# One loop for the leaf norm and the gated scan, batch by batch, in place of two stages

## The chip, the cores and the metric

The kernel runs on one core of a Trainium2 chip. The metric is the device time of one execution in microseconds (us). Its engines are named as in the profile: PE (TensorE matmul; PEld is its weight load), DVE (VectorE), ACT (ScalarE), POOL (GpSimd) and SP (SyncE, which here only issues DMAs).

## The reference

Sixteen sequences of 256 tokens with 128 features go through four parts, each followed by a layer norm over the features: a causal attention, a routed feed-forward (every token goes through a binary tree to one of 256 small leaves), a gated scan, and six layers of local attention. The change concerns the end of the second part, the whole third and the start of the fourth:

```
x = layernorm(x + y + leaf_ff(y))                 # end of the second part: y is what its attention left
g, v, d = x @ Wg.T + bg, x @ Wv.T + bv, x @ Wd.T + bd
u = sigmoid(g) * tanh(v);  a = 0.001 + 0.998 * sigmoid(d)
h[t] = a[t] * h[t-1] + u[t]                       # along the tokens of a sequence
x = layernorm(x + h)
for layer in range(6): x = local_attention_and_ffn(x, Wqkv[layer], ...)
```

## The kernel before

The activations lie transposed in SBUF: 128 features on the partitions, 16 x 256 tokens along the free axis, in a tensor X with padding between sequences. The stages follow one another, each in a block of its own: all engines meet at the end of a block, its semaphores are cleared (L28), and the next block begins. Within a block every engine runs its own list of instructions in the order written, and semaphores tie the lists together. The work of the two stages that concern us is cut into eight batches (NB) of two sequences, that is 512 columns or four tiles of 128 tokens.

The **leaf norm** is `add_and_norm` with `leaf` set (L1549, called at L1731). POOL gathers the 4096 leaf rows from DRAM in 32 indirect DMAs (`gather_rows`, L1400), a semaphore for each quarter (PARTS = 4, so two batches). Meanwhile DVE adds X into the running sum b_XN (`presummed`, L1675). Then, for batch b: PE turns four tiles of gathered rows (`turned`, L1596), DVE adds them (`summed`, L1683), PE forms the mean over features by a product with a matrix of 1/128 (L1603), DVE subtracts it (`centre`, L1690), ACT squares (L1641), PE sums the squares into one column for each tile (`var`, L1610), ACT takes the root (L1647), DVE inverts it (L1696), PE spreads it over the partitions (`spread`, L1619), and DVE scales into X (L1700). All PSUM tiles are doubled, and each engine's list is skewed: in step i PE does `turned(i)`, `mean(i-1)`, `var(i-3)` and `spread(i-4)`, so that four batches are under way at once.

The **gated scan** is `gated_scan` (L1789). For batch b: PE makes three products of X with the gate weights into a ring of five PSUM banks (L1835), ACT applies sigmoid, tanh and sigmoid (L1881), DVE makes u and a (L1925, L1926), runs the recurrence in two scans (L1933) and adds X (L1938); then comes the same norm as above, with the square on POOL (L1905), the result in X0 (L1956) and a copy back to X by POOL (L1911). It is skewed too:

```
            for i in range(NB + 4):
                if i < NB:
                    gates(i)
                if 1 <= i < NB + 1:
                    mean(i - 1)
                if 3 <= i < NB + 3:
                    var(i - 3)
                if i >= 4:
                    spread(i - 4)
```

In this block SP also fetches the first layer's projection weights, 1536 KB, into d_W_whole (L1824).

The **layer stage** is `local_attention_layers` (L1994). SP first issues five loads of constants (L2191 to L2195), then waits for the weights' semaphore, passes it on (`load_projections`, L2200) and issues the scales (L2206). DVE waits for all five constants and then splits the weights, chunk by chunk, into high and low parts (`split_weights`, L2779 to L2783), which PE's first product needs (L2284). From there on the layers run as a pipeline over 192 tiles to the end of the kernel, where a last `add_and_norm` (tag "o") follows.

Of the kernel before, what the change touches and what calls it, by code (L numbers as in the profile page):

```python
# [1548 lines left out]
def add_and_norm(nc, dram, X, Y, tag, ident, leaf=None, out=None, s_out=None):  # L1549

    with ExitStack() as ctx:
# [13 lines left out]
        names = "memset_done turned presum r_ready mean_done xc_ready xsq_ready var_done std_ready rstd_ready spread_done x_ready".split()  # L1565
        s = {n: ctx.enter_context(nc.semaphore(f"{tag}_{n}")) for n in names}
        ctx.callback(clear_semaphores, nc, s)
        if leaf is not None:
            F, f_dram, pos, f_arrived = leaf
            ps_f = ctx.enter_context(nc.psum_tensor(f"{tag}_f", [128, 2, 512], F32))  # L1570
# [8 lines left out]
        @block.sync  # L1579
        def _(sp):  # L1580
            if out is not None:
                for b in range(NB):
                    sp.wait_ge(s["x_ready"], b + 1)
                    sp.dma_start(out.rearrange("d (b t) -> d b t", t=T)[:, BATCH * b:BATCH * b + BATCH, :], pair(b)).then_inc(s_out, 16)
                sp.wait_ge(s_out, 16 * NB)

        @block.tensor
        def _(pe):
            pe.wait_ge(s["memset_done"], 2)

            def turned(b):
                pe.wait_ge(f_arrived[b * PARTS // NB], 16 * NT // PARTS)
                if b >= 2:
                    pe.wait_ge(s["r_ready"], b - 1)
                for t in range(BTILES):
                    mm = nc.tensor.transpose(ps_f[:, b % 2, 128 * t:128 * t + 128], F[:, BTILES * b + t, :], ident[:])  # L1596
                mm.then_inc(s["turned"], 1)
# [25 lines left out]
            for i in range(NB + 4):  # L1623
                if leaf is not None and i < NB:
                    turned(i)
                if 1 <= i < NB + 1:
                    mean(i - 1)
                if 3 <= i < NB + 3:
# [3 lines that stand above are left out]
# [23 lines left out]
        @block.gpsimd  # L1655
        def _(pool):
            nc.gpsimd.memset(eps[:], 1e-5).then_inc(s["memset_done"], 1)  # L1657
            nc.gpsimd.memset(mean_w[:], 1.0 / D).then_inc(s["memset_done"], 1)  # L1658
            if leaf is not None:
                gather_rows(nc, F, f_dram, pos, 0, f_arrived)  # L1660
                for part in range(PARTS):
                    pool.wait_ge(f_arrived[part], 16 * NT // PARTS)
            else:
                for b in range(NB):
                    if b >= 3:
                        pool.wait_ge(s["mean_done"], b - 2)
                        pool.wait_ge(s["xc_ready"], b - 2)
                    nc.gpsimd.tensor_tensor(flat(r[:, b % 3, :]), pair(b), flat(Y[:, BT * b:BT * b + BT]), ALU.add)\  # L1668
                        .then_inc(s["r_ready"], 1)

        @block.vector
        def _(dve):
            def presummed(b):
                part = flat(Y[:, BT * b:BT * b + BT])
                nc.vector.tensor_tensor(part, part, pair(b), ALU.add).then_inc(s["presum"], 1)  # L1675

            def summed(b):
                dve.wait_ge(s["turned"], b + 1)
                dve.wait_ge(s["presum"], b + 1)
                if b >= 3:  # L1680
                    dve.wait_ge(s["mean_done"], b - 2)
                    dve.wait_ge(s["xc_ready"], b - 2)
                nc.vector.tensor_tensor(r[:, b % 3, :], Y[:, BT * b:BT * b + BT], ps_f[:, b % 2, :], ALU.add).then_inc(s["r_ready"], 1)  # L1683

# [17 lines left out]
            if leaf is not None:  # L1702
                for b in range(NB):
                    presummed(b)
            for i in range(NB + 4):
                if leaf is not None and i < NB:
                    summed(i)
# [8 lines left out]
def fast_feedforward_block(nc, dram, X, rows_dram, out_dram, scattered, gathered, arrived, bias_dram, ident):  # L1716

    with ExitStack() as ctx:
        XN = ctx.enter_context(nc.sbuf_tensor("b_XN", [128, SEQS * T], F32))
# [11 lines left out]
        add_and_norm(nc, dram, X, XN, "l", ident, leaf=(Q, out_dram[0], pos, arrived[1]))  # L1731
# [54 lines left out]
GATE_BANKS = 5  # L1786


def gated_scan(nc, dram, X, X0, W_whole, s_w, ident, W, bias):  # L1789

    with ExitStack() as ctx:
# [4 lines left out]
        eps = sb("eps", [128, 1])  # L1796
        gate = sb("gate", [128, 2, 3, BT])
# [4 lines left out]
        xc = sb("xc", [128, 4, BT])  # L1802
        xsq = sb("xsq", [128, 3, BT])
        std = sb("std", [128, 2, BTILES])
        rstd = sb("rstd", [128, 2, BTILES])
        ps = ctx.enter_context(nc.psum_tensor("c_gates", [128, GATE_BANKS, 512], F32))
        ps_mean = ctx.enter_context(nc.psum_tensor("c_mean", [128, 512], F32))
        ps_var = ctx.enter_context(nc.psum_tensor("c_var", [128, 512], F32))
        ps_rstd = ctx.enter_context(nc.psum_tensor("c_spread", [128, 512], F32))
        names = """memset_done gates_done gate_ready u_ready a_ready h_ready r_ready mean_done xc_ready  # L1810
# [11 lines left out]
        @block.sync  # L1822
        def _(sp):
            sp.dma_start(W_whole[:], dram["Wqkv"][0]).then_inc(s_w, 16)  # L1824

        @block.tensor
        def _(pe):
            pe.wait_ge(s["memset_done"], 2)

            def gates(b):  # L1830
                for n in range(3):
# [3 lines left out]
                    nc.tensor.matmul(ps[:, job % GATE_BANKS, :], W[:, n, :], pair(b), start=True, stop=True).then_inc(s["gates_done"], 1)  # L1835
# [7 lines left out]
            def var(b):  # L1843
                pe.wait_ge(s["xsq_ready"], b + 1)
                if b >= 1:
                    pe.wait_ge(s["std_ready"], b)
                for t in range(BTILES):
                    mm = nc.tensor.matmul(ps_var[:, t:t + 1], xsq[:, b % 3, 128 * t:128 * t + 128], mean_w[:, 0:1], start=True, stop=True)
# [11 lines left out]
            for i in range(NB + 4):  # L1860
                if i < NB:
                    gates(i)
                if 1 <= i < NB + 1:
                    mean(i - 1)
                if 3 <= i < NB + 3:
                    var(i - 3)
                if i >= 4:
                    spread(i - 4)

        @block.scalar  # L1870
        def _(act):
            act.wait_ge(s["memset_done"], 2)

            def gates(b):
# [3 lines left out]
                for n in range(3):  # L1878
                    job = 3 * b + n
                    act.wait_ge(s["gates_done"], job + 1)  # L1880
                    nc.scalar.activation(gate[:, b % 2, n, :], ps[:, job % GATE_BANKS, :], (ACT.Sigmoid, ACT.Tanh, ACT.Sigmoid)[n],  # L1881
                                         bias=bias[:, n:n + 1]).then_inc(s["gate_ready"], 1)

            def deviation(b):
# [3 lines left out]
                nc.scalar.activation(std[:, b % 2, :], ps_var[:, 0:BTILES], ACT.Sqrt, bias=eps[:, 0:1]).then_inc(s["std_ready"], 1)  # L1888

            for i in range(NB + 3):  # L1890
                if i < NB:
                    gates(i)
                if i >= 3:
                    deviation(i - 3)

        @block.gpsimd
        def _(pool):
            nc.gpsimd.memset(eps[:], 1e-5).then_inc(s["memset_done"], 1)
            nc.gpsimd.memset(mean_w[:], 1.0 / 128).then_inc(s["memset_done"], 1)

            def squared(b):
                pool.wait_ge(s["xc_ready"], b + 1)
# [1120 lines left out]
```

## Time and profile before

| | us |
|---|---|
| median of three runs (4414.6 to 4422.17) | 4416.63 |
| the profiled execution | 4420.1 |
| its span in the profile | 4418.2 |
| leaf norm, from POOL's first gather to the last X | 1144.5 to 1201.8 |
| gated scan, from its first product to POOL's last copy | 1202.9 to 1261.9 |
| layer stage, from SP's first issue | 1262.8 |

Times within the execution count from the start of the span. In a row of the timeline the first number is the start, the second the duration of the one instruction, or of the merged run of several (x4); the bracket at the end is how long the engine had been idle before, and what ended that. The table of windows gives for a stretch each engine's busy time and instruction count, the granted clock of PE (1.00 is 2.4 GHz, 0.50 is 1.2 GHz), the share of the DMA engines and what they moved. Matmuls are pipelined and their ends are modelled, so PE's rows overlap a little.

### The profile page before, as it was taken

To read this page: it belongs to the slowest core of one execution; us is meant where nothing else is said; L and a number is where in the kernel's file an instruction comes from. 1 tells how busy PE (TensorE), PEld (TensorE's weight loads), DVE (VectorE), ACT (ScalarE), POOL (GpSimd) and SP (SyncE) were. 2 spreads that over 40 slices of the span, in tenths; PEclk is the share of its full clock that TensorE was granted. 3 is DMA by queue.
4 is the path that set the end of the run, shared out by engine and by line. 5 is a ranking of instruction groups with operands and counts; after the bars stand their busy time and mean duration, and the time that the engine had idled before them with its cause. 6 is when DMAs were issued, how large, how long until landed. Compare 5 with 4: busy or idle time off the path is not lost. (4 is left out here: it accounts for less than half of the span.)

```text
span 4418.2 us, 193006 instructions
## 1 busy us (share of the span) xinstructions
PE 3980.9 (90%) x73408; PEld 3300.9 (75%) x73409; DVE 3452.6 (78%) x6394; ACT 3385.6 (77%) x6255; POOL 2758.9 (62%) x3194
## 2 busy tenths in 40 slices
PE   6888878974678999999999999999999999999997
PEld 3444445753457888888888888888887888888886
DVE  5566546533377899999999999999899999999994
ACT  5767534543347899899989999899998999899995
POOL 3333227633346777677767777677776777677772
PEclk8989898997879999999999999999999999999999
DMA  4000034622212111211112111221112111121111
GB/s 163 1 0 0 0 116 140 225 74 83 68 36 53 45 49 46 61 49 46 46 46 70 46 45 46 56 56 49 46 45 64 47 47 50 54 56 45 46 46 40
DMA packets 141379, 254.22 MB, mean 58 GB/s; under 512 B 33984, under 2 KB 56640, under 8 KB 136640
## 3 DMA queue, kind: packets, MB, share of 16 engines
q1 hardware_dynamic: 133088, 235.11, 18.4%
q0 software_dynamic: 8192, 17.84, 1.4%
q8 instruction: 56, 0.92, 0.1%
q14 instruction: 43, 0.35, 0.0%
HBM read 70.38 MB, written 44.04 MB: 26 GB/s over the span
## 5 line engine op out<-in xcount | busy, mean ns | idle before, releaser
L2714 POOL TENSOR_TENSOR d_rc<-d_rc,d_rs 128x512 f32<-128x512 f32 x768 | 967.7, 1281 | 314.9 <-DVE d_rs L2797 277.2
L2724 POOL TENSOR_TENSOR d_rc<-d_rc,d_inv 128x1024 f32<-128x1024 f32 x384 | 723.0, 1903 | 127.2 <-DVE d_inv L2818 127.1
L2531 ACT ACTIVATE d_sq<-d_pair 128x512 f32<-128x512 f32 x768 | 454.8, 592 | 236.3 <-DVE d_rs L2797 139.5
L2284 PE MATMUL d_pair<-d_W_high,d_xs_high 128*128 128x512 f32 x1152 | 523.3, 454 | 94.9 <-issue 41.4
L2797 DVE TENSOR_TENSOR d_rc<-d_pair,d_rot 128x512 f32<-128x512 f32 x768 | 524.2, 683 | 15.4 <-ACT d_sq L2531 9.5
L2797 DVE TENSOR_TENSOR d_rs<-d_pair,d_rot 128x512 f32<-128x512 f32 x768 | 521.9, 680 | 0.0
L2284 PE MATMUL d_pair<-d_W_low,d_xs_high 128*128 128x512 f32 x1152 | 462.4, 401 | 0.0
L2284 PE MATMUL d_pair<-d_W_high,d_xs_low 128*128 128x512 f32 x1152 | 460.9, 400 | 0.0
L2807 DVE TENSOR_REDUCE d_ss<-d_sq 128x16 f32<-128x1024 f32 x384 | 448.1, 1208 | 0.0
L2825 DVE TENSOR_REDUCE d_mx<-d_pair 128x16 f32<-128x1024 f32 x192 | 234.8, 1223 | 217.4 <-PE d_pair L2370 217.4
L2431 PEld LDWEIGHTS d_pair<-d_OT,d_Wo 128*128 128x128 f32 x3072 | 372.9, 192 | 18.2 <-issue 1.5
L2431 PE MATMUL d_pair<-d_OT,d_Wo 128*128 128x128 f32 x3072 | 374.6, 275 | 0.9 <-issue 0.8
L2328 PE MATMUL d_pair<-d_ident,d_rc 128*128 128x128 f32 x3072 | 367.3, 273 | 1.0 <-ACT d_sq L2531 1.0
L2284 PEld LDWEIGHTS d_pair<-d_W_high,d_xs_high 128*128 128x128 f32 x1152 | 221.3, 192 | 185.2 <-issue 153.2
L2328 PEld LDWEIGHTS d_pair<-d_ident,d_rc 128*128 128x128 f32 x3072 | 341.6, 141 | 2.1 <-issue 1.7
L2403 PE MATMUL d_pair<-d_VW,d_PT 64*32 64x64 f32 x18432 | 281.8, 225 | 17.7 <-issue 17.7
L2370 PEld LDWEIGHTS d_pair<-d_KT,d_QT 64*32 64x32 f32 x24576 | 254.6, 105 | 50.9 <-issue 50.9
L2370 PE MATMUL d_pair<-d_KT,d_QT 64*32 64x64 f32 x24576 | 286.3, 225 | 6.8 <-issue 6.8
L2403 PE MATMUL d_pair<-d_V,d_PT 64*32 64x64 f32 x6144 | 283.9, 226 | 2.0 <-issue 2.0
L2403 PEld LDWEIGHTS d_pair<-d_VW,d_PT 64*32 64x32 f32 x18432 | 255.1, 105 | 23.0 <-issue 15.0
L2594 ACT ACTIVATE d_OT<-d_pair 128x1024 f32<-128x1024 f32 x192 | 197.4, 1028 | 86.3 <-PE d_pair L2328 86.3
L2284 PEld LDWEIGHTS d_pair<-d_W_high,d_xs_low 128*128 128x128 f32 x1152 | 220.8, 192 | 53.2
(400 smaller groups left out, 10401.9 us busy)
## 6 DMA issues: line engine op xcount, KB each, us to landing
d_VW<-d_V SPq DMA_DIRECT2D x768, 128.0 KB, 2.4
d_VW<-d_V SPq DMA_DIRECT2D x576, 64.0 KB, 2.0
leaf_rows<-a_zeros SPq DMA_DIRECT2D x12, 1152.0 KB, 14.6
q_xrow<-leaf_rows SPq DMA_DIRECT2D x24, 576.0 KB
leaf_out<-q_yrow SPq DMA_DIRECT2D x24, 512.0 KB
d_W_whole<-Wqkv_dram SPq DMA_DIRECT2D x7, 1536.0 KB, 6.2
f_xrow<-leaf_rows SPq DMA_DIRECT2D x8, 576.0 KB, 3.6
b_table<-q_w_dram SPq DMA_DIRECT2D x4, 1024.0 KB, 8.6
```

The lines of the kernel that those rows point to most:

```text
L2284: mm = nc.tensor.matmul(target, x_part[:, t.par, :], w_part[:, c, :], start=n == 0, stop=n == 2)
L2328: mm = nc.tensor.transpose(ps[:, hp // 4, (hp % 4) * 128:(hp % 4) * 128 + 128], source(hp), ident[:])
L2370: mm = nc.tensor.matmul(s_pair[WIN * w:WIN * w + WIN, odd, hp * DH:hp * DH + DH], QT[rows, hp, WIN * w:WIN * w + WIN], KT[rows, hp, at + W ...
L2403: mm = nc.tensor.matmul(o_pair[WIN * w:WIN * w + WIN, odd, hp * DH:hp * DH + DH], PT[rows, hp, WIN * w:WIN * w + WIN], window_values(t, w, ...
L2431: mm = nc.tensor.matmul(proj_bank[:, 0:128], Wo[:, hp, :], OT[:, hp, :], start=hp == 0, stop=hp == HP - 1)
L2531: nc.scalar.activation(sq[:, half, 512 * j:512 * j + 512], ps[:, j, :], ACT.Square).then_inc(s[f"s{qk}{j}_ready"], 1)
L2594: nc.scalar.activation(OT[:].rearrange("p h t -> p (h t)"), flat_pair(ot_pair), ACT.Copy).then_inc(s["ot_ready"], 1)
L2714: nc.gpsimd.tensor_tensor(own[:, :, a, :], own[:, :, a, :], other[:, :, 1 - a, :], ALU.add).then_inc(s[f"add{qk}_ready"], 1)
L2724: nc.gpsimd.tensor_tensor(heads(rc[:, t.par, half, :]), heads(rc[:, t.par, half, :]), inv[:, t.par, half, :].unsqueeze(2).to_broadcast([12 ...
L2797: ins = nc.vector.tensor_tensor(heads(target), heads(ps[:, j, :]), rot[:, t.par, half, cs, :].unsqueeze(1).to_broadcast([128, HP, DH]), AL ...
L2807: nc.vector.tensor_reduce(ss[:, half, :], heads(sq[:, half, :]), AX_X, ALU.add).then_inc(s[f"ss{qk}_ready"], 1)
L2825: nc.vector.tensor_reduce(mx[:], s_pair[:].rearrange("p a (h n) -> p (a h) n", n=DH), AX_X, ALU.max)\
```

## The change

The two stages become one block with one loop, `leaf_norm_and_scan`. In PSUM every tile is single but for the gates' ring, which has two banks instead of five; the SBUF tiles are two deep. Both squares are on ACT. The scan's result goes back into the running sum, which is now X0 (called Y here), and POOL's copies into X stand behind the gather in POOL's list. The first layer's weights are fetched by SP at the head of the layer stage. The core of the diff (what else it does is to delete the old branches and to rename):

```
-        fast_feedforward_block(nc, dram, X, rows_dram, out_dram, scattered, gathered, arrived, bias_dram, ident)
         X0 = ctx.enter_context(nc.sbuf_tensor("X0", [128, SEQS * T], F32))
-        W_whole = ctx.enter_context(nc.sbuf_tensor("d_W_whole", [128, W_CHUNKS, 512], F32))
-        s_w = ctx.enter_context(nc.semaphore("w_whole_in"))
-        gated_scan(nc, dram, X, X0, W_whole, s_w, ident, C_W, C_bias)
+        fast_feedforward_block(nc, dram, X, X0, rows_dram, out_dram, scattered, gathered, arrived, bias_dram, ident, C_W, C_bias)
...
-        add_and_norm(nc, dram, X, XN, "l", ident, leaf=(Q, out_dram[0], pos, arrived[1]))
+        leaf_norm_and_scan(nc, dram, X, XN, Q, out_dram[0], pos, arrived[1], ident, C_W, C_bias)
...
-GATE_BANKS = 5
+GATE_BANKS = 2
```

PE's waits, where they matter, and its list:

```
+            def turned(b):
+                pe.wait_ge(f_arrived[b * PARTS // NB], 16 * NT // PARTS)
+                if b >= 1:
+                    pe.wait_ge(s["leaf_r_ready"], b)
...
+            def leaf_var(b):
+                pe.wait_ge(s["leaf_xsq_ready"], b + 1)
+                if b >= 1:
+                    pe.wait_ge(s["leaf_std_ready"], b)
+                if b >= 3:
+                    pe.wait_ge(s["std_ready"], b - 2)
...
             def gates(b):
+                pe.wait_ge(s["leaf_x_ready"], b + 1)
                 for n in range(3):
                     job = 3 * b + n
                     if job >= GATE_BANKS:
                         pe.wait_ge(s["gate_ready"], job - GATE_BANKS + 1)
...
-            for i in range(NB + 4):
+            for i in range(NB + 3):
                 if i < NB:
+                    turned(i)
+                    leaf_mean(i)
+                if 3 <= i:
+                    var(i - 3)
+                if i < NB:
+                    leaf_var(i)
+                if 3 <= i:
+                    spread(i - 3)
+                if 2 <= i < NB + 2:
+                    mean(i - 2)
+                if i < NB:
+                    leaf_spread(i)
                     gates(i)
```

ACT's list:

```
             for i in range(NB + 3):
+                if 3 <= i:
+                    squared(i - 3)
+                if 1 <= i < NB + 1:
+                    gates(i - 1)
                 if i < NB:
-                    gates(i)
-                if i >= 3:
+                    leaf_squared(i)
+                if 3 <= i:
                     deviation(i - 3)
+                if i < NB:
+                    leaf_deviation(i)
```

POOL's list:

```
+            gather_rows(nc, F, f_dram, pos, 0, f_arrived)
...
+            for b in range(NB):
+                copied(b)
```

DVE's list:

```
+            for b in range(NB):
+                presummed(b)
+            for i in range(NB + 3):
                 if i < NB:
-                    scanned(i)
...
+                    summed(i)
+                if 2 <= i < NB + 2:
+                    gated(i - 2)
+                if i < NB:
+                    leaf_centre(i)
+                if 2 <= i < NB + 2:
+                    scanned(i - 2)
+                if 3 <= i:
                     inverse(i - 3)
+                if 2 <= i < NB + 2:
+                    residual(i - 2)
+                if i < NB:
+                    leaf_inverse(i)
+                if 3 <= i:
+                    scaled(i - 3)
+                if i < NB:
+                    leaf_scaled(i)
+                if 2 <= i < NB + 2:
+                    centre(i - 2)
```

And the layer stage:

```
         @block.sync
         def _(sp):
+            sp.dma_start(W_whole[:], dram["Wqkv"][0]).then_inc(s["w_in"], 16)
             sp.dma_start(ident[:], dram["ident"]).then_inc(s["consts_in"], 16)
...
             def load_projections(l):
-                if isinstance(l, int) and l == 0:
-                    sp.wait_ge(s_w, 16)
-                    sp.sem_inc(s["w_in"], 16)
-                else:
+                if not (isinstance(l, int) and l == 0):
```

In step i the lists work on the leaf batch i, on the gates of batch i-1 (ACT), on the scan of batch i-2 (DVE) and on the second norm of batch i-3.

## Rows read from the trace of the kernel before

**Rows 1.** Windows: stretch, length, busy (count) of PE, PEld, DVE, ACT, POOL, PEclk, DMA

```profile
1144.00:1157.00 13.00, 0.00 (x0) 0.00 (x0) 4.73 (x8) 0.00 (x0) 10.08 (x10) 0.50 0.15 40
1157.00:1187.00 30.00, 19.53 (x69) 13.62 (x70) 8.60 (x14) 4.56 (x8) 21.76 (x24) 0.63 0.20 53
1187.00:1202.00 15.00, 14.07 (x110) 12.44 (x108) 9.14 (x18) 3.42 (x10) 0.00 (x0) 1.00 0.01 2
1202.50:1219.00 16.50, 12.88 (x29) 5.18 (x30) 10.42 (x18) 9.42 (x14) 1.44 (x4) 1.00 0.25 96
1219.00:1245.00 26.00, 23.53 (x106) 14.10 (x106) 20.56 (x39) 19.86 (x26) 7.08 (x8) 0.98 0.00 1
1245.00:1262.00 17.00, 14.34 (x58) 12.77 (x58) 4.61 (x10) 0.79 (x3) 5.08 (x7) 0.50 0.00 0
```

**Rows 2.** Timeline, start of the leaf norm: gather, first transposes, first mean

```profile
1144.50 1.47 POOL L1400 DMA_INDIRECT b_Q<-leaf_out,b_pos  x1 [0.48 <-issue]
...
1157.54 1.94 PE L1596 MATMUL l_f<-ident,b_Q 128*128 128x128 f32 x8 [21.35 <-DMA b_Q<-leaf_out,b_pos]
...
1159.40 2.07 PE L1603 MATMUL l_ps<-l_r,l_mean_w 128*128 128x512 f32 x2
```

**Rows 3.** Timeline, scan stage in its steady state: gates, table loads, u of two batches

```profile
1220.65 2.82 PE L1835 MATMUL c_gates<-X,c_W 128*128 128x512 f32 x6
...
1223.15 1.84 ACT L1881 ACTIVATE c_gate<-c_gates,c_bias 128x512 f32<-128x512 f32 x3
...
1225.01 1.28 ACT L1888 ACT_TABLE_LOAD   x1
1225.03 0.69 DVE L1925 TENSOR_TENSOR c_u<-c_gate 128x512 f32<-128x512 f32 x1 [1.71 <-ACT c_gate L1881]
...
1226.31 0.26 ACT L1888 ACTIVATE c_std<-c_var,c_eps 128x4 f32<-128x4 f32 x1
...
1230.39 0.69 DVE L1925 TENSOR_TENSOR c_u<-c_gate 128x512 f32<-128x512 f32 x1 [0.98 <-ACT c_gate L1881]
```

**Rows 4.** Timeline, leaf norm: the operations of a batch at either clock

```profile
1167.47 1.12 PE L1596 MATMUL l_f<-ident,b_Q 128*128 128x128 f32 x4 [5.99 <-DMA b_Q<-leaf_out,b_pos]
...
1179.91 1.71 PE L1610 MATMUL l_var<-l_mean_w,l_xsq 128*128 128x1 f32 x8
...
1187.63 0.60 PE L1596 MATMUL l_f<-ident,b_Q 128*128 128x128 f32 x4
...
1188.06 1.02 PE L1603 MATMUL l_ps<-l_r,l_mean_w 128*128 128x512 f32 x2
1188.43 0.68 DVE L1683 TENSOR_TENSOR l_r<-b_XN,l_f 128x512 f32<-128x512 f32 x1
...
1188.92 0.95 PE L1610 MATMUL l_var<-l_mean_w,l_xsq 128*128 128x1 f32 x8
...
1189.73 1.14 PE L1619 MATMUL l_spread<-ident,l_rstd 128*128 128x128 f32 x8
1189.85 0.63 ACT L1641 ACTIVATE l_xsq<-l_xc 128x512 f32<-128x512 f32 x1 [2.30 <-DVE l_xc L1690]
```

**Rows 5.** Timeline, end of the scan stage: mean, spread, last copy

```profile
1245.12 2.05 PE L1841 MATMUL c_mean<-c_r,c_mean_w 128*128 128x512 f32 x2 [2.48 <-DVE c_xc L1946]
...
1251.94 2.06 PE L1856 MATMUL c_spread<-ident,c_rstd 128*128 128x128 f32 x8
...
1261.25 0.61 POOL L1911 COPY X<-X 128x512 f32<-128x512 f32 x1 [2.31 <-DVE X L1956]
```

**Rows 6.** Start of the layer stage: two of the timeline; line 1824's time to landing

```profile
1262.81 0.33 SPq L2191 DMA_DIRECT2D d_ident<-ident_dram  x1
...
1266.96 0.72 DVE L2779 TENSOR_SCALAR d_W_cut<-d_W_whole 128x512 uint32<-128x512 uint32 x1 [5.91 <-DMA d_centre<-centre_dram]
...
DMA to landing us min/median/max: 6.6/6.6/6.6
```

**Rows 7.** Windows: one stretch of the leaf attention (columns as in the first group)

```profile
920.00:926.00 6.00, 3.40 (x22) 2.59 (x21) 2.81 (x11) 3.50 (x11) 4.48 (x6) 1.00 0.22 56
```

More of the change, by code:

```diff
@@ L1546, in _, with add_and_norm @@
                     residual(i - 3)
-def add_and_norm(nc, dram, X, Y, tag, ident, leaf=None, out=None, s_out=None):
+def add_and_norm(nc, dram, X, Y, tag, ident, out, s_out):
     with ExitStack() as ctx:
@@ L1564, in add_and_norm @@
         ps_rstd = ctx.enter_context(nc.psum_tensor(f"{tag}_spread", [128, 2, 512], F32))
-        names = "memset_done turned presum r_ready mean_done xc_ready xsq_ready var_done std_ready rstd_ready spread_done x_ready".split()
+        names = "memset_done r_ready mean_done xc_ready xsq_ready var_done std_ready rstd_ready spread_done x_ready".split()
         s = {n: ctx.enter_context(nc.semaphore(f"{tag}_{n}")) for n in names}
         ctx.callback(clear_semaphores, nc, s)
-        if leaf is not None:
-            F, f_dram, pos, f_arrived = leaf
-            ps_f = ctx.enter_context(nc.psum_tensor(f"{tag}_f", [128, 2, 512], F32))
         block = ctx.enter_context(nc.Block())
@@ L1580, in _ @@
         def _(sp):
[L1581 to L1585, printed above, removed]
+            for b in range(NB):
+                sp.wait_ge(s["x_ready"], b + 1)
+                sp.dma_start(out.rearrange("d (b t) -> d b t", t=T)[:, BATCH * b:BATCH * b + BATCH, :], pair(b)).then_inc(s_out, 16)
+            sp.wait_ge(s_out, 16 * NB)
         @block.tensor
@@ L1589, in _ @@
             pe.wait_ge(s["memset_done"], 2)
[L1591 to L1597, printed above, removed]
             def mean(b):
@@ L1623, in _ @@
             for i in range(NB + 4):
-                if leaf is not None and i < NB:
-                    turned(i)
                 if 1 <= i < NB + 1:
@@ L1658, in _ @@
             nc.gpsimd.memset(mean_w[:], 1.0 / D).then_inc(s["memset_done"], 1)
[L1659 to L1662, printed above, removed]
-            else:
[L1664 to L1669, printed above, removed]
+            for b in range(NB):
+                if b >= 3:
+                    pool.wait_ge(s["mean_done"], b - 2)
+                    pool.wait_ge(s["xc_ready"], b - 2)
+                nc.gpsimd.tensor_tensor(flat(r[:, b % 3, :]), pair(b), flat(Y[:, BT * b:BT * b + BT]), ALU.add)\
+                    .then_inc(s["r_ready"], 1)
         @block.vector
         def _(dve):
[L1673 to L1683, printed above, removed]
             def centre(b):
@@ L1796, in gated_scan @@
         eps = sb("eps", [128, 1])
+        leaf_r = sb("leaf_r", [128, 2, BT])
+        leaf_xc = sb("leaf_xc", [128, 2, BT])
+        leaf_xsq = sb("leaf_xsq", [128, 2, BT])
+        leaf_std = sb("leaf_std", [128, 2, BTILES])
+        leaf_rstd = sb("leaf_rstd", [128, 2, BTILES])
         gate = sb("gate", [128, 2, 3, BT])
@@ L1801, in gated_scan @@
         r = sb("r", [128, 2, BT])
-        xc = sb("xc", [128, 4, BT])
-        xsq = sb("xsq", [128, 3, BT])
+        xc = sb("xc", [128, 2, BT])
+        xsq = sb("xsq", [128, 2, BT])
         std = sb("std", [128, 2, BTILES])
         rstd = sb("rstd", [128, 2, BTILES])
[L1806 to L1810, printed above, removed]
+        bank = lambda name: ctx.enter_context(nc.psum_tensor("c_" + name, [128, 512], F32))
+        ps_f, ps_leaf_mean, ps_leaf_rstd, ps_var, ps_mean, ps_rstd = (bank(n) for n in ("f", "leaf_mean", "leaf_spread", "var", "mean", "spread"))
+        ps_gates = ctx.enter_context(nc.psum_tensor("c_gates", [128, GATE_BANKS, 512], F32))
+        ps_leaf_var, ps_scan_var = ps_var[:, 0:BTILES], ps_var[:, 8:8 + BTILES]
+        names = """memset_done turned presum leaf_r_ready leaf_mean_done leaf_xc_ready leaf_xsq_ready leaf_var_done leaf_std_ready
+            leaf_rstd_ready leaf_spread_done leaf_x_ready gates_done gate_ready u_ready a_ready h_ready r_ready mean_done xc_ready
             xsq_ready var_done std_ready rstd_ready spread_done x_ready copied gate""".split()
@@ L1844, in var @@
                 pe.wait_ge(s["xsq_ready"], b + 1)
+                pe.wait_ge(s["leaf_std_ready"], min(b + 3, NB))
                 if b >= 1:
```

135 lines of the change are left out of this document (86 added, 49 removed).

## The prediction

> **What bounds the kernel now.** I read the windows first, because the change concerns 118 us out of 4418 and only two boundaries of what surrounds them. In the leaf norm PE does nothing until the first rows have come, then runs at a mean clock of 0.63 while POOL gathers to about 1186, and only in the last 15 us is it dense and at full clock [rows 1]. The gather issues a row every 1.25 us, ten of them busy 10.08 us in the 13 us window, and the first transposes start at 1157.5, 13 us after the first gather [rows 2]. So up to about 1187 the gather's landings end the waits, not the norm's work, and here idle time could be used. The scan stage is another matter: PE is busy 23.53 of 26 us at clock 0.98 [rows 1], a new batch starts every 5.4 us (u of one batch at 1225.03, of the next at 1230.39) [rows 3], and the five gate banks and four-batch skew keep PE fed. Its last 17 us run at 0.50, although PE is busy 14.34 of them [rows 1]. The idea behind such a merge is to do scan work while the gather lands. Whether that pays depends on how long one step of the new loop lasts.
>
> **The step of the new loop.** The leaf batch i goes through all its operations, from `turned(i)` to `gates(i)`, within one step of PE's list, and `turned(i+1)` stands behind `gates(i)`. Nothing of the next leaf batch can overlap it. I follow one steady step (i from 3 to 7) at full clock from the end of `leaf_scaled(i-1)`:
> - DVE does `centre(i-3)`, 0.68 by the row of the sum (same shape), ACT squares it, 0.63 [rows 4]; meanwhile PE has done the first gate product. ACT then loads the sigmoid table, 1.28, and does the first sigmoid, 0.61 (a third of 1.84) [rows 3]. With releases of 0.03 to 0.05 each: 3.3 us.
> - With two banks the third gate product of i-1 waits for that sigmoid. It holds PE for 0.9 (a third of 2.82 [rows 3]), and only then come the four transposes, 0.60 [rows 4]: 4.85.
> - Sum 0.68, mean 1.02 (1.1 from an idle start, my choice), centre 0.68, square 0.63 [rows 4], each waiting for the last: 8.1. DVE's u and a and ACT's other gates fit beside these.
> - ACT loads the root's table again, 1.28, and does the older batch's root, 0.26 [rows 3]: 9.7. `leaf_var(i)` waits for that root, since both variances share a bank.
> - `leaf_var`, 0.95 [rows 4] and some 0.25 for its weights; then PE has the older batch's spread (0.9 until the next may start), the mean of i-2 (0.9) and `leaf_spread` 1.14, and DVE `leaf_scaled` 0.68: **14.5 us**.
>
> In place of 3.1 us for a leaf batch and 5.4 for a scan batch, this is one step of 14.5, and its terms are waits, not work: PE's own operations in it come to about 9.6 us.
>
> At half clock the same step has PE's longer rows: transposes 1.12, var 1.71 [rows 4], mean 2.07 [rows 2], spread 2.06 [rows 5]. The five parts then end at 4.05, 6.5, 10.75, 12.3 and **20.3 us**.
>
> Which clock? The scan stage shows how it falls. After a mean, four one-column sums and a spread PE was idle 2.48 us, and the next mean took 2.05 instead of 1.02 [rows 5]; from then on sums and spreads nearly without pause stayed at 0.50 to the stage's end [rows 1]. In the new step, `var(i-3)`, then about 2.3 us of waiting, then `leaf_var(i)` stand in a row, worse than that stretch. The leaf norm shows the rise: a denser run of transposes, mean and spread brought a mean of 0.63 back to 1.00 from 1187 on [rows 1]. I therefore take full clock for the first four parts (9.7) and half for the last (var 2.2, spread 1.8, mean 1.26, leaf spread 2.06, scaling 0.7): **17.8 us**. The ends, 14.5 and 20.3, stay for the range.
>
> **The sum.** The first batch starts at 1157.5 as now and cannot overlap anything; at half clock it takes 1.12 + 0.68 + 2.07 + 0.68 + 0.63 + 2.3 + 0.26 + 0.18 + 2.06 + 0.68, with releases 11.1. Steps 1 and 2 lack the older batches: 11.7 and 12.1 at full, 16.3 and 17.0 at half clock, taken at 14.0 and 14.5. Five steady steps: 89.0. The three draining steps follow a chain of centre, square, var, root, inverse, spread, mean and again centre, with one table load left: 9.7, 5.3 and 4.5 us at full clock and POOL's copy 0.8, together 20.3; 28.8 at half; taken 24.5. The loop ends at 1157.5 + 153.1 = 1310.6. The last copy now ends at 1261.86 [rows 5], so the two stages are **48.8 us** later. The boundary between them, about 1.1 us, is gone and already in this, since both ends are counted from the same start. The work moved from POOL to ACT (eight squares of 0.63) is in the step; POOL's copies stand behind its gather, but the first is due after 1190, when the gather has ended, so this costs nothing.
>
> **The weights.** DVE now starts splitting 4.15 us after SP's first issue, released by the last constant; the weights, fetched in the scan stage, were there long before, 6.6 us after their issue [rows 6]. After the change they are issued first in the layer stage, and the five constants behind them. DVE starts no sooner than 6.6 us after the first issue: 2.5 later. If the constants' data must also wait behind 1.5 MB, it is up to 5. Nothing hides this, as the pipeline's first product needs the split. I take **3 us**; the other 192 tiles are untouched.
>
> Together +51.8 us on the profiled execution's 4420.1, which is 3.5 above the median of 4416.63. From the median: **4468.4 us**, 1.2% slower. About 0.2% (8.8 us) is what a measurement of this kernel can tell from no change.
>
> **A rule weighed.** In the scan stage the gates' last function ends at 1224.99, the load starts at 1225.01 and the root at 1226.31, 0.02 us after its end [rows 3]: the load costs its 1.28 and no more. The Trainium skill, "ScalarE: Activation LUTs", section "What ACT_TABLE_LOAD costs", adds a drain of about 1.38 us to each switch of sets. By that rule the 17 switches of the new loop would add an estimated 23 us to the sum and bring it to about 4492. The row speaks against it.
>
> **The rivals.**
> - *The clock stays full* (chance 0.25). For it: the leaf attention held 1.00 with PE busy only 3.40 of 6 us [rows 7]. Against it: the pause around `leaf_var` has only one-column sums on either side. Step 14.5: loop 11.1 + 11.7 + 12.1 + 72.5 + 20.3 = 127.7, 23.3 later, with the weights 26.3: 4443.
> - *The clock never recovers* (0.13). For it: the whole drain of the scan stage at 0.50. Against it: the gate products are the densest work in the loop. Loop 11.1 + 16.3 + 17.0 + 101.5 + 28.8 = 174.7, with the weights +73.3: 4490.
> - *The waits overlap and PE's own work sets the step* (0.06, half of it faster). Its place is the single chain from `turned` to `gates`: were it to run beside the older batches' work as the code seems to want, a step would last about 8.4 us, PE's holding times, and the loop 11.1 + 7 x 8.4 + 20.3 = 90.2: 1247.7, which with 3 us for the weights is 11 us earlier than now: 4406. It decides below about 9.8 us per step, where the loop breaks even; a partial overlap, near that point, has the other half and is no change. The written order speaks against it, as the third gate product and the next transposes are in one list.
> - *A switch of tables costs its drain as well* (0.03): one load in step 0 and two in each of steps 1 to 8, 17 in all, each with at most its 1.28 again, 22 us: 4490. The 0.02 us on either side of the load [rows 3] speak against it.
> - *The change does not move the fetch in effect* (0.03): were the constants late anyway, the weights would cost nothing and the time were 4465, within my range.
>
> **How the numbers follow.** My forecast of a mixed clock has 0.50 and spans 4456 to 4482. The range goes from the full clock's 4443, less 5 for terms that overlap better than I let them, to the half clock's 4490 and 2 for later constants: 4438 to 4492, which leaves out some 0.15. Faster by over 0.2% only in the full overlap, 0.03; within 0.2% in the partial one, 0.03; slower 0.94.
>
> **What would show it.** In the changed profile the start of one batch's transposes should follow the last's by 14 to 20 us, with the transposes waiting for the gate products and those for the first sigmoid; ACT should load tables twice a step; the gather should end near 1186 with at most three leaf batches done; `leaf_var` should start right after a root of another batch; var and spread should be at half, gates mostly at full clock; the last copy should end near 1311; DVE's first split should come about 7 us after SP's first issue of the layer stage. I am wrong if steps are under 10 us, if the leaf chain of one batch overlaps the next, or if the layers themselves change in length.

## The result, and the profile after

The changed kernel takes 4466.19 us (median of six runs, 4460.46 to 4468.42) where the kernel before takes 4418.64 beside it: 1.0104 times as long, 95% interval 1.0091 to 1.0117. That is 1% slower, 47.6 us. The profiled execution took 4465.11 us, its span is 4463.3 us.

The windows of the changed kernel, with the columns of [rows 1], over the same part of the program:

```profile
1157.00:1187.00 30.00, 21.86 (x60) 12.13 (x60) 4.65 (x9) 10.96 (x14) 21.84 (x24) 0.63 0.20 53
1187.00:1202.00 15.00, 10.80 (x31) 5.45 (x32) 6.67 (x12) 6.12 (x9) 0.00 (x0) 0.77 0.00 0
1202.00:1230.00 28.00, 19.73 (x85) 14.16 (x84) 11.65 (x23) 9.34 (x14) 1.22 (x2) 0.82 0.00 1
1230.00:1262.00 32.00, 22.46 (x90) 15.31 (x88) 11.61 (x22) 12.02 (x18) 1.23 (x2) 0.79 0.00 1
1262.00:1305.00 43.00, 27.72 (x105) 18.39 (x104) 17.37 (x32) 13.51 (x20) 2.46 (x4) 0.73 0.00 0
```

No engine is full anywhere. From 1202 to 1262 PE is busy 42.2 of 60 us at a clock of about 0.8, DVE 23.3, ACT 21.4. The loop is not short of an engine; it waits. One steady step shows for what. This is its timeline, from the end of one `leaf_scaled` (1211.93) to the end of the next (1228.78); left out are PE's weight loads, POOL's copy, the reciprocals and those rows of DVE and ACT that nothing on the way from one end to the other waits for:

```profile
1211.24 0.69 DVE L1974 TENSOR_TENSOR X<-c_leaf_xc,c_leaf_spread 128x512 f32<-128x512 f32 x1 [1.56 <-PE c_leaf_spread L1825]
...
1211.98 1.98 PE L1835 MATMUL c_gates<-X,c_W 128*128 128x512 f32 x4 [0.78 <-DVE X L1974]
...
1212.56 0.63 ACT L1907 ACTIVATE c_xsq<-c_xc 128x512 f32<-128x512 f32 x1 [5.22 <-DVE c_xc L2005]
1213.21 1.28 ACT L1900 ACT_TABLE_LOAD   x1
1214.51 1.27 ACT L1900 ACTIVATE c_gate<-c_gates,c_bias 128x512 f32<-128x512 f32 x2
...
1215.25 1.13 PE L1835 MATMUL c_gates<-X,c_W 128*128 128x512 f32 x2 [1.28 <-ACT c_gate L1900]
...
1216.21 0.60 PE L1800 MATMUL c_f<-ident,b_Q 128*128 128x128 f32 x4
...
1216.85 0.69 DVE L1956 TENSOR_TENSOR c_leaf_r<-X,c_f 128x512 f32<-128x512 f32 x1 [4.32 <-PE c_f L1800]
...
1217.59 1.12 PE L1807 MATMUL c_leaf_mean<-c_leaf_r,c_mean_w 128*128 128x512 f32 x2 [0.78 <-DVE c_leaf_r L1956]
...
1218.55 0.95 PE L1849 MATMUL c_var<-c_mean_w,c_xsq 128*128 128x1 f32 x8
...
1218.75 0.69 DVE L1964 TENSOR_TENSOR c_leaf_xc<-c_leaf_r,c_leaf_mean 128x512 f32<-128x512 f32 x1 [0.28 <-PE c_leaf_mean L1807]
...
1219.47 0.63 ACT L1885 ACTIVATE c_leaf_xsq<-c_leaf_xc 128x512 f32<-128x512 f32 x1 [2.38 <-DVE c_leaf_xc L1964]
1220.12 1.28 ACT L1913 ACT_TABLE_LOAD   x1
1221.42 0.26 ACT L1913 ACTIVATE c_std<-c_var,c_eps 128x4 f32<-128x4 f32 x1
...
1221.82 1.84 PE L1816 MATMUL c_var<-c_mean_w,c_leaf_xsq 128*128 128x1 f32 x8 [2.33 <-ACT c_std L1913]
...
1223.53 2.06 PE L1857 MATMUL c_spread<-ident,c_rstd 128*128 128x128 f32 x8
...
1225.37 1.79 PE L1841 MATMUL c_mean<-c_r,c_mean_w 128*128 128x512 f32 x2
...
1226.99 1.05 PE L1825 MATMUL c_leaf_spread<-ident,c_leaf_rstd 128*128 128x128 f32 x8
...
1228.09 0.69 DVE L1974 TENSOR_TENSOR X<-c_leaf_xc,c_leaf_spread 128x512 f32<-128x512 f32 x1 [1.78 <-PE c_leaf_spread L1825]
```

Read it along the brackets. The third gate product (1215.25) was released by ACT's first sigmoid, behind a table load; the transposes of the next batch come only after it; sum, mean, centre and square each wait for the last; a second table load stands ahead of an older batch's root; and `leaf_var` (1221.82) was idle 2.33 us for that root. From there variance, spread and most of the mean take twice their time in [rows 4]: the granted clock is 0.50 from 1220.1 to 1226.8, so here it fell while PE waited. The leaf spread is back at 1.05 and full clock. The gather ends no wait here: in the whole loop only the first transposes wait for its rows. The step lasts 16.85 us for one batch of each kind of work.

And the end of the block with the start of the layer stage in the timeline:

```profile
1303.65 0.61 POOL L1937 COPY X<-X 128x512 f32<-128x512 f32 x1 [5.61 <-DVE X L2016]
1308.48 0.33 SPq L2266 DMA_DIRECT2D d_W_whole<-Wqkv_dram  x1
...
1316.42 0.43 DVE L2852 TENSOR_SCALAR d_W_cut<-d_W_whole 128x512 uint32<-128x512 uint32 x1 [12.97 <-DMA d_centre<-centre_dram]
```

Each engine's part of a block ends with a DRAIN instruction. POOL's own queue, by the block's line 1754 (ns min/median/max, first and last start):

```profile
L1754 POOLq DRAIN  x1: 2989/2989/2989, 1304.0 to 1304.0; - x1
```

In the kernel before, the same view of the block's line of the leaf norm (L1551, which serves the last norm of the kernel too; the longer one is the leaf norm's) and of the scan stage (L1791):

```profile
L1551 POOLq DRAIN  x2: 1276/1966/2656, 1187.6 to 4401.3; - x2
```

```profile
L1791 POOLq DRAIN  x1: 695/695/695, 1261.2 to 1261.2; - x1
```

And the transfers that SP then issues, in the DMA view (KB each, us from issue to landing):

```profile
d_W_whole<-Wqkv_dram SPq DMA_DIRECT2D x1, 1536.0 KB, 6.4
...
d_centre<-centre_dram SPq DMA_DIRECT2D x1, 64.0 KB, 5.3
```

These answer to [rows 5, 6]. From the end of the last copy to SP's first issue it was 0.95 us (1261.86 to 1262.81) and is 4.22 (1304.26 to 1308.48). POOL's drain of 2.99 us in place of 0.70 ends 2.69 us behind the copy (before 0.07), which is 2.6 of the 3.27; the other 0.65 lie between the drain's end and SP's issue (0.88 before, 1.53 now). From SP's first issue to DVE's first split it was 4.15 and is 7.94, and what DVE waits for is a small constant that takes 5.3 us to land.

### The profile page after: what moved, and what is told of

The parts are those of the page before. It is cut to its first block and busy times, and to the rows that moved or that the text cites. A ratio compares the mean times of both kernels' runs of the same rounds, so it can differ in the third digit from the quotient of the medians.

```text
span 4463.3 us, 193014 instructions
## 1 busy us (share of the span) xinstructions
PE 3999.0 (90%) x73408; PEld 3304.4 (74%) x73409; DVE 3451.3 (77%) x6394; ACT 3401.6 (76%) x6269; POOL 2754.9 (62%) x3184
## 5 line engine op out<-in xcount | busy, mean ns | idle before, releaser
L2787 POOL TENSOR_TENSOR d_rc<-d_rc,d_rs 128x512 f32<-128x512 f32 x768 | 968.9, 1283 | 315.3 <-DVE d_rs L2870 277.4
L2870 DVE TENSOR_TENSOR d_rc<-d_pair,d_rot 128x512 f32<-128x512 f32 x768 | 524.2, 683 | 13.8 <-ACT d_sq L2604 8.8
L2476 PEld LDWEIGHTS d_pair<-d_VW,d_PT 64*32 64x32 f32 x18432 | 255.7, 105 | 21.4 <-issue 13.4
L2667 ACT ACTIVATE d_OT<-d_pair 128x1024 f32<-128x1024 f32 x192 | 197.4, 1028 | 85.2 <-PE d_pair L2401 85.1
## 6 DMA issues: line engine op xcount, KB each, us to landing
leaf_rows<-a_zeros SPq DMA_DIRECT2D x12, 1152.0 KB, 14.6
```

Source lines behind the costliest of these rows:

```text
L2476: mm = nc.tensor.matmul(o_pair[WIN * w:WIN * w + WIN, odd, hp * DH:hp * DH + DH], PT[rows, hp, WIN * w:WIN * w + WIN], window_values(t, w, ...
L2667: nc.scalar.activation(OT[:].rearrange("p h t -> p (h t)"), flat_pair(ot_pair), ACT.Copy).then_inc(s["ot_ready"], 1)
L2787: nc.gpsimd.tensor_tensor(own[:, :, a, :], own[:, :, a, :], other[:, :, 1 - a, :], ALU.add).then_inc(s[f"add{qk}_ready"], 1)
L2870: ins = nc.vector.tensor_tensor(heads(target), heads(ps[:, j, :]), rot[:, t.par, half, cs, :].unsqueeze(1).to_broadcast([128, HP, DH]), AL ...
```

## The experiments

One table of measures serves for all. "Loop" is from the first transposes to the end of the last copy into X (before: 1157.54 to 1261.86, 104.3 us; after: 1157.57 to 1304.26, 146.7), "step" the mean of the last four steady steps, from one start of the gate products to the next. From the first gather to the first transposes it is 13 us in all of them. Each ratio is to runs of the kernel before made beside that kernel: their median was 4418.64 for the changed kernel, 4420.84 for three_banks, own_var_bank, tables_early and filler, 4422.52 for copies_on_act, w_early, const_first and listed_orders, and 4418.06 for the other three. A gain "in the median" below is how much nearer a kernel comes to the median beside it than the changed kernel, which is 47.6 above its own.

| kernel | loop | step | copy to SP's issue | issue to split | median | ratio to before (95%) |
|---|---|---|---|---|---|---|
| before | 104.3 | | 0.95 | 4.15 | 4418.64 | 1 |
| after | 146.7 | 16.96 | 4.22 | 7.94 | 4466.19 | 1.0104 (1.0091 to 1.0117) |
| three_banks | 137.1 | 15.43 | 4.22 | 8.09 | 4458.27 | 1.0081 (1.0064 to 1.0098) |
| own_var_bank | 140.4 | 15.71 | 4.22 | 7.92 | 4463.77 | 1.0097 (1.0080 to 1.0113) |
| tables_early | 132.3 | 13.97 | 4.22 | 7.87 | 4449.01 | 1.0060 (1.0043 to 1.0077) |
| filler | 138.4 | 14.40 | 4.22 | 7.87 | 4463.54 | 1.0094 (1.0077 to 1.0111) |
| copies_on_act | 146.7 | 16.97 | 1.56 | 8.29 | 4465.04 | 1.0093 (1.0076 to 1.0110) |
| w_early | 146.8 | 17.11 | 4.23 | 4.24 | 4463.49 | 1.0091 (1.0074 to 1.0108) |
| const_first | 146.7 | 16.96 | 4.22 | 8.89 | 4464.25 | 1.0094 (1.0077 to 1.0111) |
| fetch_alone | 104.5 | | 0.95 | 7.99 | 4421.83 | 1.0008 (0.9999 to 1.0018) |
| all_small | 119.4 | 11.43 | 1.55 | 4.30 | 4431.21 | 1.0027 (1.0015 to 1.0039) |
| listed_orders | 84.4 | | 1.55 | 4.17 | 4401.36 | 0.9952 (0.9936 to 0.9969) |
| listed_3deep | 79.4 | | 1.15 | 3.88 | 4396.80 | 0.9947 (0.9933 to 0.9960) |

Several of these edits are worth 3 to 10 us, near what a median of four runs can tell (single runs of one kernel spread over 2 to 13 us). Of the kernels that start from the changed one, only tables_early, all_small and the two listed orders have an interval clear of the changed kernel's; for the other edits the verdicts rest on the intervals of the profile, each of one execution, and the time alone does not show them.

**A third gate bank.**

```
-GATE_BANKS = 2
+GATE_BANKS = 3
...
+        ps_leaf_rstd = ps_f
```

> Gathered rows and the leaf norm's spread share one PSUM bank, and the bank set free becomes a third gate bank. Theory of one chain: the third gate product no longer waits for the first sigmoid, so the next transposes start about 1.2 us sooner in each of steps 1 to 7; a steady step falls from 16.85 to about 15.6 us, the loop ends about 9 us sooner, the time is near 4457. Rival (the operations of a step overlap and something else, such as DVE or the clock, sets the step): the step stays at 16.85 and the time at 4466.

Confirmed by the rows: 1.53 us a step and 9.6 in the loop; the gain in the median is 10.1. PE's timeline has all six passes of the gate products in one piece, and the transposes start 2.7 us after the first in place of 4.2:

```profile
1256.73 2.84 PE L1836 MATMUL c_gates<-X,c_W 128*128 128x512 f32 x6 [0.78 <-DVE X L1975]
1259.41 0.60 PE L1801 MATMUL c_f<-ident,b_Q 128*128 128x128 f32 x4
```

**A bank of its own for the leaf variance.**

```
+        ps_leaf_var, ps_scan_var = ps_lvar[:, 0:BTILES], ps_var[:, 8:8 + BTILES]
...
-                if b >= 3:
-                    pe.wait_ge(s["std_ready"], b - 2)
...
-                pe.wait_ge(s["leaf_std_ready"], min(b + 3, NB))
```

> The same sharing, but the free bank goes to the leaf variances, so that leaf_var no longer waits for the older batch's root. Theory of one chain: leaf_var (1.84) goes beside ACT's table load and older root; the steps that have an older batch (3 to 7) lose 1.2 us at full clock and up to 2 at half: 5 x 1.2 to 2, 6 to 10 us, time 4456 to 4460. If the pause of 2.3 us before leaf_var is also what brings the clock down, spread and mean behind it come back to full clock, another 1.7 us a step: down to 4448. Rival (the wait is hidden behind ACT's list anyway): no change.

The first part held in the rows: 1.25 us a step, 6.3 in the loop. The time, 4463.77, lies above the 4456 to 4460 expected and can't be told from the changed kernel's. The second part did not hold. PE's timeline in one step:

```profile
1217.67 1.05 PE L1815 MATMUL c_leaf_var<-c_mean_w,c_leaf_xsq 128*128 128x1 f32 x8 [0.66 <-ACT c_leaf_xsq L1883]
1219.46 2.08 PE L1855 MATMUL c_spread<-ident,c_rstd 128*128 128x128 f32 x8 [0.74 <-DVE c_rstd L2009]
1221.33 1.68 PE L1840 MATMUL c_mean<-c_r,c_mean_w 128*128 128x512 f32 x2
```

`leaf_var` goes as soon as its square is there and at full clock, but the spread and most of the mean behind it are at half all the same. The pause of 2.33 us ahead of `leaf_var` is not what alone brings the clock down.

**Tables loaded while ACT is idle.**

```
                     gates(i - 1)
+                    nc.scalar.activation(dummy[:, 0:1], eps[:, 0:1], ACT.Sqrt)
...
                     leaf_deviation(i)
+                    nc.scalar.activation(dummy[:, 1:2], eps[:, 0:1], ACT.Sigmoid)
```

> ACT does a one-column square root on a dummy right behind the gates and a one-column sigmoid right behind the leaf norm's root, so both tables are loaded while ACT is idle. Theory of one chain: both loads of 1.28 us lie on it, one ahead of the first sigmoid, one ahead of the older root; a step falls by 2.4 to 2.6 us, seven steps by 17 to 18 us, time near 4448. Rival (the loads lie in idle time of ACT, and the chain goes past them by the PE and DVE work): no change beyond 2 us.

ACT's timeline in one step:

```profile
1245.78 1.28 ACT L1921 ACT_TABLE_LOAD   x1
1247.07 0.20 ACT L1921 ACTIVATE c_dummy<-c_eps 128x1 f32<-128x1 f32 x1
1248.13 0.63 ACT L1886 ACTIVATE c_leaf_xsq<-c_leaf_xc 128x512 f32<-128x512 f32 x1 [0.86 <-DVE c_leaf_xc L1967]
1248.67 0.25 ACT L1914 ACTIVATE c_std<-c_var,c_eps 128x4 f32<-128x4 f32 x1
```

The load now ends before ACT's next wait, and the older root follows the leaf square without a gap. Both loads were on the chain: 3.0 us a step (more than the 2.56 of two loads, since in some steps the half-clock stretch is shorter as well), 19.4 in the median. The loop of the profiled execution gained 14.4: its step 1 was at half clock and took 14.6 us, 1.7 more than in the changed kernel.

**Dummy products for the clock.**

```
                     var(i - 3)
+                if 3 <= i < NB:
+                    for _ in range(2):
+                        nc.tensor.matmul(ps_f[:], mean_w[:], leaf_r[:, i % 2, :], start=True, stop=True)
```

> Two dummy products of 512 columns into the idle bank of the gathered rows, in PE's pause between the older batch's variance and leaf_var, in steps 3 to 7; nothing else. Theory (the pause of 2.3 us brings the granted clock down): leaf_var, spread and mean go at 1.00 instead of about 0.5, part 5 falls from 7.1 to about 4.8 us, 5 steps give 11 us, time near 4455. Rival (the short one-column products or the waits elsewhere in the step bring it down): leaf_var stays near 1.8 and the time within 2 us, or up to 3 us more as the dummies run into leaf_var.

PE's timeline from the dummies on:

```profile
1220.41 1.96 PE L1869 MATMUL c_f<-c_leaf_r,c_mean_w 128*128 128x512 f32 x4
1222.87 1.02 PE L1816 MATMUL c_var<-c_mean_w,c_leaf_xsq 128*128 128x1 f32 x8 [0.50 <-ACT c_std L1916]
1223.76 1.14 PE L1857 MATMUL c_spread<-ident,c_rstd 128*128 128x128 f32 x8
1224.73 1.02 PE L1841 MATMUL c_mean<-c_r,c_mean_w 128*128 128x512 f32 x2
```

Work that computes nothing makes the step 2.56 us shorter: every product behind it is at full clock, in all five steps. The step is 14.40, which is what the prediction worked out for full clock (14.5). The five steady steps give 12.3 us; the loop keeps 8.3 of them, as step 2 was 2.4 slower in this execution and the loop's last steps, which have no dummies, 1.4. The time, 4463.54 where 4455 was expected, does not tell this from the rival's 2; it is the rows that decide, and they show the clock. With own_var_bank beside it: here products in that stretch held the clock, and a shorter pause alone did not. What in the stretch makes it fall stays open.

**The copies from POOL to ACT.** The eight copies become `nc.scalar.activation(..., ACT.Copy)` at the head of ACT's part of a step, and POOL's list ends with the gather.

> The eight copies into X go from POOL to ACT, at the head of ACT's part of a step, where ACT is idle; POOL's list in this block then ends with its gather. Theory (the 4.22 us between the last copy and SP's first issue are POOL's drain of 2.99 us after its gather's 32 transfers, now at the block's end): the drain goes beside the loop, the boundary falls to about 1.0 us, the steps stay at 16.9, time near 4463. Rival (the boundary is long because the block has more semaphores or more code than the old one): it stays near 4.2 us and the time at 4466.

The last copy and SP's first issue in the timeline, and the drains of the block's line:

```profile
1300.65 0.63 ACT L1918 ACTIVATE X<-X 128x512 f32<-128x512 f32 x1 [2.49 <-DVE X L2016]
1302.84 0.33 SPq L2266 DMA_DIRECT2D d_W_whole<-Wqkv_dram  x1
```

```profile
L1754 POOLq DRAIN  x1: 2656/2656/2656, 1184.8 to 1184.8; - x1
...
L1754 ACTq DRAIN  x1: 659/659/659, 1300.7 to 1300.7; - x1
```

For the drain the mechanism is shown: it now runs at 1184.8, beside the loop, with 2.66 us, and the boundary is 1.56 us instead of 4.22 (ACT's own drain, 0.66, comes last). The 0.6 above the 0.95 of the kernel before stays; there DVE reaches its DRAIN at line 28, where the semaphores are cleared, 0.6 us behind SP (in the changed kernel at 1308.2 and 1307.6; before at 1262.6 and 1262.4). Why is not shown, and the rival of more semaphores or code stays open for this part. The median is too coarse to show 2.7.

**The weights early, or behind the constants.** In the first kernel the fetch goes back to the head of the merged block. In the second, whose edit is this, it is only issued last:

```
-            sp.dma_start(W_whole[:], dram["Wqkv"][0]).then_inc(s["w_in"], 16)
             sp.dma_start(ident[:], dram["ident"]).then_inc(s["consts_in"], 16)
...
             sp.dma_start(centre[:], dram["centre"]).then_inc(s["consts_in"], 16)
+            sp.dma_start(W_whole[:], dram["Wqkv"][0]).then_inc(s["w_in"], 16)
```

> The weights' tensor is kept through the routed stage (where the rows of its output use the same memory) and fetched by SP at the head of the merged block; the layer stage passes the semaphore on, as the kernel before did. Theory (the constants land 5.2 to 6.1 us after their issue because they go behind the weights): they land in 1.7 to 2.7 us again, DVE's first split comes about 4.2 us after SP's first issue in place of 7.94, time near 4462.4. Rival (the constants are late for another reason): the first split stays 6 us or more after the first issue.

> The weights stay in the layer stage, but are issued behind the five constants. Theory (DVE's start is set by constants that go behind the weights' data): the constants land 1.7 to 2.7 us after their issue; now the weights are last, issued some 2.4 us later and there 6.4 us after that, so the first split comes 8.5 to 9 us after SP's first issue: 0.6 to 1 us later than now, time 4466 to 4467. Rival (the constants' own transfers are slow in this place): they still take over 5 us, and the first split comes 9 us or more after the first issue by them.

Both rows are as the theory says; the times (4463.49 and 4464.25) can't be told from the changed kernel's, and the second, expected 0.6 to 1 us later, came out 1.9 lower. With the weights early the constants land in 1.9 to 2.8 us and the split starts 4.24 us after SP's first issue. Issued last, the weights are what DVE waits for, in the timeline of that kernel:

```profile
1314.70 0.43 DVE L2852 TENSOR_SCALAR d_W_cut<-d_W_whole 128x512 uint32<-128x512 uint32 x1 [13.92 <-DMA d_W_whole<-Wqkv_dram]
```

In the DMA view its constants are early again:

```profile
d_centre<-centre_dram SPq DMA_DIRECT2D x1, 64.0 KB, 2.9
```

**The fetch alone.** The kernel before, with only the fetch moved to the head of the layer stage.

> The kernel before with only the fetch moved: SP issues the weights at the head of the layer stage, ahead of the five constants. Theory: constants land over 5 us after their issue, DVE's first split comes 7.5 to 8 us after SP's first issue in place of 4.15; 3.4 to 3.9 us slower. Rival (only in the merged block, after its gather, are the constants late): first split about 6.6 us after the first issue or less, at most 2.5 slower.

DVE's first split in the timeline of that kernel:

```profile
1271.34 0.43 DVE L2776 TENSOR_SCALAR d_W_cut<-d_W_whole 128x512 uint32<-128x512 uint32 x1 [9.74 <-DMA d_centre<-centre_dram]
```

That is 7.99 us after SP's first issue (1263.35), with 5.5 to 6.2 us to landing for the constants: 3.8 us more than before, with no merged block around. The median lies 3.8 above the one beside it as well, but the interval takes in 1, so by time alone this part can't be told from nothing.

**All small edits together**, with one dummy product in place of two.

> The small edits together in the unchanged order of the step: three gate banks, tables loaded early, one dummy product (the pause is shorter with the table loaded), copies on ACT, weights early. Theory (a step is one chain whose stalls add up): at full clock third gate product and transposes end at 3.4, the square at 6.6, the older root at 6.95, and the part from the leaf variance on takes 4.64 as with two dummies: a steady step of 11.6 in place of 16.95, loop about 114 from the first transposes to the last copy in place of 146.7, boundary and fetch 6.4 less: time near 4427, still above the kernel before, whose two stages take 104.3 over the same stretch. Rival (the stalls overlap, and taking one away bares the next): step above 13.5, time above 4440. Rival (without stalls the merge as written is worth it): below 4415.

The steady step is 11.43 us (11.6 expected), the terms add up as a chain's do. The loop is 119.4 where 114 was expected: steps 1 to 3, with PE at half clock in parts of them, took 12.5, 13.5 and 13.8 us, and the end of the loop, mostly at half clock, 23.1 for 24.4. The gain in the median is 34.4 us, which leaves it 13.2 above the kernel before. With the three largest stalls of the step's chain taken out or filled, the merged loop is 15 us longer than the two stages were.

**Another order.** All three engines' lists are written out so that an operation stands where its operands will be ready; they were found by trying orders against the durations of the rows above, with 0.06 us for each release. The head of PE's list (T transposes, LM, LV, LS leaf mean, variance and spread, G0.1 second gate product of batch 0, M, V, SP those of the scan's norm):

```
+PE_ORDER = """T0 LM0 T1 LV0 LM1 LS0 LV1 G0.0 G0.1 T2 LS1 LM2 T3 G0.2 G1.0 G1.1 LV2 LM3 G1.2 M0 LV3 T4 LS2 V0
...
+            run_list(PE_ORDER, dict(T=turned, LM=leaf_mean, LV=leaf_var, LS=leaf_spread, M=mean, V=var, SP=spread, G=gate))
```

> PE's, ACT's and DVE's lists of the merged block are written out so that an operation stands where its operands are ready (leaf batches run ahead of the gates, two or three batches under way at once); the two means share a PSUM bank and the two variances have one each; copies on ACT and weights early as in the two kernels above. Nothing is computed otherwise. Theory (the change is slow because each step is one chain in one order, not because the stages are merged): with the durations of the trace at full clock such lists end 82 us after the first transposes, in place of 146.7; with a part of it at half clock 90 to 100. The last copy ends at 1240 to 1258, the time is 4397 to 4415, below both kernels. Rival (a merged loop is too sparse for PE's clock): at half clock the same lists take 152 us, last copy near 1310, time near 4460.

> Written-out lists as before, found for SBUF buffers three deep in place of two. By the same working from durations such lists end 79.1 us after the first transposes, where the ones for two buffers came to 82.2 (and took 84.4 on the chip): 3 us less, 4398. Rival (PE's own work and the gather bound the loop already): no difference, 4401.

Windows of the first of the two:

```profile
1157.00:1187.00 30.00, 26.39 (x110) 17.37 (x111) 13.38 (x24) 13.64 (x20) 22.75 (x24) 0.78 0.20 52
1187.00:1202.00 15.00, 14.51 (x86) 10.37 (x85) 11.19 (x23) 10.60 (x18) 0.94 (x1) 1.00 0.04 11
1202.00:1230.00 28.00, 26.41 (x123) 15.95 (x123) 20.62 (x37) 22.22 (x33) 0.00 (x0) 1.00 0.00 1
```

PE is busy 67.3 of 73 us, and at full clock from 1187 to 1230. The loop takes 84.4 us where the durations gave 82.2, and the kernel is faster than both others. With buffers three deep the loop takes 79.4 (79.1 by the durations); the two loops can be told apart, the two times can't. Against the kernel before, the first saves 19.9 in the loop and loses 0.6 at the boundary; the median shows 21.2. These kernels change the order and the sharing of the banks together, with the copies on ACT and the weights early. The first's loop is 62.3 us shorter than the changed kernel's, all small edits without the order gave 27.3, and the variances' own bank, which those lack, 6.3. So neither the merge nor the rows' slow arrival was at fault, but for the most part the order.

## Why the prediction was right, and where it missed

The forecast, 4468.4, is 2.2 above the median, and the likeliest case, a mixed clock, is the one that came. That it is so near is in part luck: the change itself was forecast at 51.8 and is 47.6, and the median of the kernel before that it was added to lay 2.0 below the one measured beside the result. Within the change a loop 6.4 too long stands against a boundary and a fetch 4.1 too short. By its steps:

- **The step as one chain** held. Parts 1 to 4 end 3.2, 4.9, 8.2 and 9.75 us after the last scaling, predicted 3.3, 4.85, 8.1 and 9.7; taking single waits away (the third gate product's, the shared variance bank's, the two table loads) shortened the step by 1.53, 1.25 and 3.0 us, where 1.2, 1.2 and 2.4 to 2.6 were expected.
- **The clock** was right in place and too pessimistic in extent. Part 5 is 7.1, not 8.1, because the leaf spread was already back at full clock. Steps 1 and 2 took 12.85 and 13.5 in place of 14.0 and 14.5, step 0 10.7 in place of 11.1, and the three draining steps 24.4 for 24.5. Five steady steps came to 85.2, not 89.0. Loop 146.7 for 153.1, so 42.4 later in place of 48.8. The reason given, a pause around `leaf_var`, is only partly right: with that pause cut from 2.33 to 0.66 us the clock fell too, and products in it held it.
- **The boundary to the layer stage** is the step that failed. The sum gave it no term of its own. It costs 3.27 us more, 2.6 of it because POOL's drain after 32 indirect transfers, formerly beside the leaf norm's end (2.66 us at 1187.6), now stands behind the loop's last copy; the cause of the other 0.65 stays open. The prediction said that POOL's copies behind the gather cost nothing; their wait for the gather did cost nothing, but they moved the drain onto the path.
- **The weights** cost 3.8 us, not 3, within the 2.5 to 5; the constants behind 1.5 MB set it, not the weights' own landing (6.4 us here).
- **The layers** did not change. From the first to the last split of weights it is 2578.7 us before and 2574.7 after; over the thirteen profiles it lies between 2573 and 2583, so the 4 us lie within what profiles of like layers differ by. At DVE's first split the kernel is 49.5 later (42.4 + 3.3 + 3.8), predicted 51.8.
- **The rivals.** Full clock: not here, though the dummies show that its 14.5 was the right size. Clock that never recovers: no, the leaf spreads (1.05) and gate products of the steady steps are at full clock. No effect of the fetch: no, with the weights early the split starts 3.7 us sooner after SP's issue. Full overlap: not with this order; with another one it came, at 84.4, where the rival had 90. (The step at which that loop would break even is 10.0 us by the prediction's own terms, not 9.8; nothing hangs on it.) A drain at each table switch: the trace speaks against it, as the root starts 0.02 us after the load's end (1221.42 after 1221.40). The Trainium skill, "ScalarE: Activation LUTs", section "What ACT_TABLE_LOAD costs", measures a load at about 1283 ns; that agrees with the 1.28 of every load here.

## What to carry to other kernels

When two pipelines are merged, follow one batch through the list of the busiest engine: if the next batch's first operation stands behind the last of this one, the loop is a chain, and its length is the sum of waits, however idle the engines look. Count what a block leaves behind too: POOL's drain came at the end of POOL's list in the block that had issued the 32 indirect transfers, and it cost nothing only where another engine was still working (2.66 us beside the loop, 2.99 on the path). And small transfers issued right behind a large one on the same queue landed no sooner than it: the constants took 5.2 to 6.1 us behind the weights, 1.9 to 2.8 with the weights fetched early.

## What was not expected of the hardware

POOL's drain at the end of a block with 32 indirect transfers took 2.66 us when it ran right behind the gather and 2.99 when it ran 118 us after the gather's end: waiting did not use it up. In the same trace it took 2.66 and 2.67 us in the two other blocks with 32 such transfers, 7.90 in the one with 160, and 0.38 to 1.28 at the end of the four other stages, which have none. And dummy products on PE made a loop faster, by 2.56 us a step, through the granted clock.
